# Four-layer graph network: normed rows, a factor copy and a scaled bias on ScalarE, with the orders of all engines redone

**Profile.** How to read it: one execution, slowest core, us unless ns; L and a number is a source line. 1 busy time by engine, 2 the same in 40 slices (tenths; PEclk the granted TensorE clock), 3 DMA queues, 4 the chain that set the end, 5 groups by cost and what they waited for, 6 DMA issues and landing times.

```text
span 993.5 us, 20310 instructions
## 1 busy us (share of the span) xinstructions
PE 915.5 (92%) x6496; PEld 838.8 (84%) x6496; DVE 888.5 (89%) x3538; ACT 744.7 (75%) x1698; POOL 327.2 (33%) x302
## 2 busy tenths in 40 slices
PE   2479999999999999999999999999999999999995
PEld 2368998898889988989989888898988999989984
DVE  4688999999999998999999999899989999998854
ACT  1457787788878778887877887787788778778764
POOL 3323343333334432323433332343323244332210
PEclk9869999999999999999999999999999999999998
DMA  5000011110101110010111101011100011100000
GB/s 159 6 17 22 23 33 33 33 33 12 33 23 32 32 32 23 20 32 22 32 32 32 30 13 32 22 32 32 32 14 30 21 32 32 32 12 12 12 12 21
DMA packets 53349, 28.27 MB, mean 28 GB/s; under 512 B 2464, under 2 KB 53024, under 8 KB 53152
## 3 DMA queue, kind: packets, MB, share of 16 engines
q1 hardware_dynamic: 53280, 27.55, 9.4%
HBM read 19.15 MB, written 8.39 MB: 28 GB/s over the span
## 4 chain that ended last, share of the span: by engine, by line
DVE 39%; PE 34%; ACT 21%; issue 4%; SPq 1%; POOL 1%; DMA 0%; DVEq 0%; ACTq 0%
ACT xh L427 9%; DVE cc L670 5%; PE bank_a L849 4%; DVE st L598 4%; PE bank_c L855 3%; ACT drt L525 3%; PE bank_a L855 3%; DVE stc L598 3%; PE bank_rb L980 2%; DVE u L638 2%; ACT z1t L518 2%; DVE t L627 2%; DVE x L647 2%; DVE vn L703 2%; DVE rn L692 2%
## 5 line engine op out<-in xcount | busy, mean ns | idle before, releaser
L862 PE MATMUL bank_conv<-c_hi,w_hi 128*128 128x264 f32 (+1 forms) x544 | 161.2, 296 | 4.4 <-DVE c_lo L621 4.4
L385 POOL TENSOR_TENSOR x2b<-x,b_bc 128x512 f32<-128x512 f32 x32 | 41.2, 1289 | 352.7 <-DVE x L831 352.7
L863 PE MATMUL bank_conv<-c_lo,w_hi 128*128 128x264 f32 (+1 forms) x544 | 156.4, 288 | 0.0
L864 PE MATMUL bank_conv<-c_hi,w_lo 128*128 128x264 f32 (+1 forms) x544 | 156.1, 287 | 0.0
L862 PEld LDWEIGHTS bank_conv<-c_hi,w_hi 128*128 128x128 f32 x544 | 102.9, 189 | 9.6 <-DVE c_lo L621 7.1
L863 PEld LDWEIGHTS bank_conv<-c_lo,w_hi 128*128 128x128 f32 x544 | 102.7, 189 | 2.4
L864 PEld LDWEIGHTS bank_conv<-c_hi,w_lo 128*128 128x128 f32 x544 | 102.5, 188 | 0.0
L598 DVE BATCH_NORM_STATS2 st<-x 128x6 f32<-128x128 f32 x384 | 83.0, 277 | 9.1 <-issue 9.0
L863 PE MATMUL bank_conv<-cs_lo,w_hi 128*128 128x256 f32 x288 | 82.2, 285 | 0.0
L862 PE MATMUL bank_conv<-cs_hi,w_hi 128*128 128x256 f32 x288 | 82.0, 285 | 0.0
L864 PE MATMUL bank_conv<-cs_hi,w_lo 128*128 128x256 f32 x288 | 81.9, 284 | 0.0
(11 more groups left out here) (211 smaller groups left out, 3055.1 us busy)
## 6 DMA issues: line engine op xcount, KB each, us to landing
x_in<-in_x SPq DMA_DIRECT2D x32, 256.0 KB, 2.9
adj_in<-in_adj SPq DMA_DIRECT2D x32, 256.0 KB, 3.2
out<-x SPq DMA_DIRECT2D x32, 256.0 KB, 2.3
w_raw<-in_conv_t SPq DMA_DIRECT2D x1, 1088.0 KB, 6.9
w_raw<-in_ih_t SPq DMA_DIRECT2D x1, 384.0 KB, 6.7
w_raw<-in_hh_t SPq DMA_DIRECT2D x1, 192.0 KB, 6.4
b_bc<-in_rows SPq DMA_DIRECT2D x2, 64.0 KB, 2.9
w<-in_w_t SPq DMA_DIRECT2D x1, 64.0 KB, 2.9
```

What stands on the lines that cost most here:

```text
L385: nc.gpsimd.tensor_tensor(x2b[:], x2[:], b2_bc[:].unsqueeze(1).broadcast_to([P, G, P]), ALU.add).then_inc(S["x2b_done"], 1)
L862: nc.tensor.matmul(dst, w_hi[:, w], hi, start=start, stop=False)
L863: nc.tensor.matmul(dst, w_hi[:, w], lo, start=False, stop=False)
L864: return nc.tensor.matmul(dst, w_lo[:, w], hi, start=False, stop=stop)
```

**Starting point.**

| what | value |
|---|---|
| time, median of three runs | 995.28 us |
| the profiled execution: time, span | 995.4 us, 993.5 us |
| PE busy | 915.5 us (92%) |
| DVE busy | 888.5 us (89%) |
| ACT busy | 744.7 us (75%) |
| POOL busy | 327.2 us (33%) |
| granted TensorE clock, mean of the span | 0.983 |
| chain that ended last, by engine | DVE 39%, PE 34%, ACT 21%, issue 4% |

**Computes.**

```python
for layer in (L0, L1, L2, L3):
    h = maximum(layernorm(x), 0); x = x + layer(h, adj)
# L0: relu(dis * (adj + I) * dis @ (h @ W.T + b)) * mask,  dis = (rowsum(adj) + 1 + 1e-8) ** -0.5
# L1: xn = layernorm(h) * gamma + beta
#     softplus(xn @ W_self + (I - s_out * adj * s_in) @ xn @ W_neigh)
# L2: d * adj * d @ (h @ weight) + bias,              d = colsum(adj) ** -0.5
# L3: conv1 (1 tap), bn, relu, conv2 (17 taps), bn, + h, relu        -> x_conv
#     s = h @ w_se.T + b_se; A = exp(-|s_n - s_m|^2)                 (mask is the adjacency)
#     x_nmp = (A * adj) @ relu(h @ w_msg.T + b_msg); GRU cell on [x_conv, x_nmp] and h
```

**Modification.** All four graphs of z1 are made by ScalarE (before: two by ScalarE, two by VectorE). ScalarE copies dlt out of PSUM (before: VectorE). ScalarE scales the first bias into a new tile bb, four operations of 128x128, and y0 is one VectorE addition of 128x512 (before: four VectorE operations that scaled and added). The order of every compute engine's list is rewritten, and for some values the step in which they are made: on TensorE the step now begins two taps before the end of the second convolution. The matmuls are the same ones. The diff, cut to its core:

```diff
 # GpSimd
+                if on[4]:
+                    pool.wait_ge(S["pind_done"], 2 * (k + 4))
+                    wait(pool, S["bb_done"], k + 3)
+                    nc.gpsimd.tensor_tensor(rsd[:], pind[:], neg_half[:], ALU.pow).then_inc(S["rsd_done"], 1)
...
 # ScalarE
+                if on[2]:
+                    act.wait_ge(S["nmq_done"], k + 2)
+                    scaled(z1, cc, q1, nmq, S["z1_done"])
...
+                if on[4]:
...
+                    act.wait_ge(S["rsd_done"], k + 4)
+                    wait(act, S["y0_done"], k + 3)
+                    for g in range(G):
+                        last = nc.scalar.activation(bb[:, g], b0_bc[:], ACT.Copy, scale=rsd[:, g:g + 1])
+                    last.then_inc(S["bb_done"], 1)
...
+                    act.wait_ge(S["l_psum"], k + 1)
+                    nc.scalar.activation(dlt[:], DLT, ACT.Copy).then_inc(S["dlt_done"], 1)
...
-                if on[3]:
-                    act.wait_ge(S["nmq_done"], k + 3)
-                    scaled(z1, cc, q1, nmq, S["z1_done"], graphs=G // 2)
...
 # VectorE
+                if on[0]:
+                    dve.wait_ge(S["r_hi_done"], k)
+                    nc.vector.tensor_tensor(pair(dr, 1, 2), both(S_ONE), pair(dr, 0, 2).bitcast(f32),
+                                            ALU.subtract).then_inc(S["r_lo_done"], 1)
                 if on[2]:
                     dve.wait_ge(S["mv1_done"], k + 2)
                     for g in range(G):
                         last = nc.vector.tensor_scalar(cc[:, g], x1[:, g], mv1[:, g, 0:1], mv1[:, g, 0:1], ALU.max, ALU.subtract)
                     last.then_inc(S["c_done"], 1)
-                if on[0]:
-                    dve.wait_ge(S["l_psum"], k)
-                    nc.vector.tensor_copy(dlt[:], DLT).then_inc(S["dlt_done"], 1)
...
-                    dve.wait_ge(S["nmq_done"], k + 2)
-                    for g in range(G // 2, G):
-                        last = nc.vector.tensor_scalar(z1[:, g], cc[:, g], q1[:, g:g + 1], nmq[:, g:g + 1], ALU.mult, ALU.add)
-                    last.then_inc(S["z1b_done"], 1)
-                if on[0]:
-                    dve.wait_ge(S["r_hi_done"], k)
-                    nc.vector.tensor_tensor(pair(dr, 1, 2), both(S_ONE), pair(dr, 0, 2).bitcast(f32),
-                                            ALU.subtract).then_inc(S["r_lo_done"], 1)
...
                     dve.wait_ge(S["w0_done"], k + 3)
-                    for g in range(G):
-                        last = nc.vector.scalar_tensor_tensor(y0[:, g], b0_bc[:], rsd[:, g:g + 1], XA[:, g], ALU.mult, ALU.add)
-                    last.then_inc(S["y0_done"], 1)
+                    dve.wait_ge(S["bb_done"], k + 3)
+                    nc.vector.tensor_tensor(y0[:], XA[:], bb[:], ALU.add).then_inc(S["y0_done"], 1)
...
 # TensorE, the end of the step
                 if on[2]:
                     pe.wait_ge(S["c1_lo_done"], k + 2)
                     taps_p(0, 9).then_inc(S["convp_done"], 1)
+                    pe.wait_ge(S["l_lo_done"], k + 2)
+                    nc.tensor.transpose(DLT, flat(dl).bitcast(f32), ident[:]).then_inc(S["l_psum"], 1)
+                    pe.wait_ge(S["ht_lo_done"], k + 2)
+                    split_product(GZ[:], W_HH + 1, ht_hi[:, q], ht_lo[:, q], True, False)
                 if on[1]:
                     pe.wait_ge(S["ht_lo_done"], k + 1)
                     split_product(GH[:], W_HH + 2, ht_hi[:, p], ht_lo[:, p], True, True).then_inc(S["gate_h_done"], 1)
                 if on[2]:
...
+                    pe.wait_ge(S["r_lo_done"], k + 2)
+                    nc.tensor.transpose(DRT, flat(dr).bitcast(f32), ident[:]).then_inc(S["r_psum"], 1)
+                if on[3]:
+                    wait(pe, S["dlt_done"], k + 2)
+                    pe.wait_ge(S["h2_done"], k + 3)
+                    per_graph(GR, lambda g: h2[:, g], lambda g: adj_t[:, (s + 2) % 4, g]).then_inc(S["a2_done"], 1)
...
+                if on[3]:
+                    pe.wait_ge(S["z2t_done"], k + 3)
+                    per_graph(XC, lambda g: z2t[:, g], lambda g: w2_sb[:]).then_inc(S["w2_done"], 1)
+                if on[2]:
+                    pe.wait_ge(S["dlt_done"], k + 2)
+                    pe.wait_ge(S["drt_done"], k + 2)
+                    nc.tensor.matmul(flat(XB), dlt[:], flat(drt), start=True, stop=True).then_inc(S["dist_done"], 1)
+                    taps_q(3, 8)
+                if on[4]:
+                    pe.wait_ge(S["z1_done"], k + 4)
+                    transposes(XA, z1).then_inc(S["z1t_psum"], 1)
+                if on[2]:
+                    pe.wait_ge(S["cs_lo_done"], k + 2)
+                    pe.wait_ge(S["pea_done"], k + 2)
+                    pe.wait_ge(S["peb_done"], k + 2)
+                    taps_r(0, 7)
```

More of the change, by code:

```diff
@@ L124, in graph_net @@
         h0t = sb("h0t", [P, G, P])
+        bb = sb("bb", [P, G, P])
         y0 = sb("y0", [P, G, P])
@@ L386, in body @@
                                             ALU.add).then_inc(S["x2b_done"], 1)
[L387 to L391, removed]
                 if isinstance(k, int) and k == -1:
@@ L396, in body @@
                     nc.gpsimd.tensor_tensor(rs2[:], pin2[:], neg_half[:, 0:G], ALU.pow).then_inc(S["rs2_done"], 1)
[L397 to L402, removed]
                 if on[3]:
@@ L410, in body @@
                     nc.gpsimd.tensor_tensor(ho[:], parity(ht[:, p], 1), pe_sb[:, 1], ALU.add).then_inc(S["ho_done"], 1)
+                    pool.wait_ge(S["pea_done"], k + 1)
+                    nc.gpsimd.tensor_tensor(he[:], parity(ht[:, p], 0), pe_sb[:, 0], ALU.add).then_inc(S["he_done"], 1)
                 if on[2]:
@@ L433, in body @@
                 if on[0]:
+                    act.wait_ge(S["cs_done"], k)
+                    nc.scalar.activation(cs_hi[:], cs[:], ACT.Copy).then_inc(S["cs_hi_done"], 1)
+                if on[2]:
+                    act.wait_ge(S["nmq_done"], k + 2)
+                    scaled(z1, cc, q1, nmq, S["z1_done"])
+                if on[-1]:
+                    act.wait_ge(S["vn_done"], k - 1)
+                    nc.scalar.activation(ne[:], vn[:], ACT.Exp, bias=gb[:, 3:4], scale=-2.0).then_inc(S["ne_done"], 1)
+                    act.wait_ge(S["ne_done"], k - 1)
+                    nc.scalar.activation(ne[:], ne[:], ACT.Ln, bias=1.0).then_inc(S["nl_done"], 1)
+                    act.wait_ge(S["nl_done"], k - 1)
+                    nc.scalar.activation(nq[:], ne[:], ACT.Exp, scale=-1.0).then_inc(S["nq_done"], 1)
@@ new lines, in body @@
+                if on[0]:
+                    act.wait_ge(S["mp_done"], k)
+                    nc.scalar.activation(msg[:], mp[:, :, 0:P], ACT.Relu).then_inc(S["msg_done"], 1)
+                if on[2]:
+                    if isinstance(k, int):
+                        act.wait_ge(S["loads_consts"], N_CONSTS * 16)
+                    act.wait_ge(S["z1t_psum"], k + 2)
+                    nc.scalar.activation(z1t[:], XA[:], ACT.Identity, bias=vec[:, 1:2], scale=vec[:, 0:1]).then_inc(S["z1t_done"], 1)
@@ new lines, in body @@
+                if on[0]:
+                    act.wait_ge(S["dist_done"], k)
+                    nc.scalar.activation(XB, XB, ACT.Exp, scale=2.0).then_inc(S["ex_done"], 1)
+                if on[3]:
+                    act.wait_ge(S["nm0_done"], k + 3)
+                    act.wait_ge(x_loaded[p], (u + 2) * 16)
+                    scaled(xh0, x_in[:, p], r0d, nm0, S["xh0_done"])
+                if on[1]:
+                    act.wait_ge(S["nm3_done"], k + 1)
+                    scaled(xh3, x3[:, s], rs3, nm3, S["xh3_done"])
@@ L434, in body @@
+                if on[0]:
                     act.wait_ge(S["a3_done"], k)
                     nc.scalar.activation(xn_hi[:], GI[:], ACT.Copy).then_inc(S["xn_hi_done"], 1)
+                if on[2]:
+                    act.wait_ge(S["w1_done"], k + 2)
+                    nc.scalar.activation(self1[:], GH[:], ACT.Copy).then_inc(S["self1_done"], 1)
+                if on[0]:
+                    act.wait_ge(S["cva_done"], k)
+                    act.wait_ge(S["cv_done"], k)
+                    nc.scalar.activation(xc_hi[:], cv[:], ACT.Relu).then_inc(S["xc_hi_done"], 1)
@@ L436, in body @@
+                if on[1]:
+                    act.wait_ge(S["ht_psum"], k + 1)
+                    nc.scalar.activation(ht_hi[:, p], XA[:], ACT.Relu).then_inc(S["ht_hi_done"], 1)
+                    act.wait_ge(S["ht_psum"], k + 1)
+                    nc.scalar.activation(ht[:, p], XA[:], ACT.Relu).then_inc(S["ht_done"], 1)
                 if isinstance(k, int) and k == -1:
@@ L478, in body @@
                         act.wait_ge(S["gate_bias"], 3)
+                    act.wait_ge(S["gr_done"], k)
+                    nc.scalar.activation(ge[:, 0], flat(GR), ACT.Exp, bias=gb[:, 0:1], scale=-1.0).then_inc(S["ge_done"], 1)
+                if on[1]:
+                    act.wait_ge(S["conv1_done"], k + 1)
```

(170 more changed lines are left out.)

158 lines of the change are left out of this document (28 added, 130 removed).

**Predicted.** The prediction took TensorE to bound the kernel (97% busy between 100 and 900 us). Some 15 us of its waits would go and about 4 us return in waits for ScalarE: 995.3 - 15 + 4 = 984 us, range 971 to 1000.

**Outcome.** Change in run time: -1.0%.

| | before | after |
|---|---|---|
| time, median | 995.29 us | 984.42 us (983.75 to 986.2) |
| ratio after / before | | 0.9896, 95% interval 0.9879 to 0.9913 |
| span of the profiled execution | 993.5 us | 984.4 us |
| PE, DVE, ACT busy | 915.5, 888.5, 744.7 us | 912.5, 832.8, 806.3 us |
| granted TensorE clock, mean | 0.983 | 0.969 |

A forecast was written before the change was run, and what follows sets the result against it.

The forecast's parts named there:

- the wait for dr: TensorE, before the transpose of dr: 12.3 us of idle time between 100 and 900 us, expected to go.
- a gain of 15 us: TensorE's idle time in the middle: 12.3 us before dr's transpose and most of 4.2 us for c_lo go.
- a loss of 4 us: TensorE in the new order: waits for ScalarE, at 90% of the step, bring back about 4 us.
- TensorE bounds the kernel: Between 100 and 900 us TensorE is busy 776.59 of 800 us (97%), VectorE 755.76, ScalarE 635.75.
- At most 23.4 us can be won in the middle: 100 to 900 us: no matmul is removed, so TensorE's 23.4 us idle are nearly all that can be won.
- Most of the wait for c_lo, 4.2 us, goes as well: TensorE before the first convolution matmul: 4.2 us of idle time with VectorE behind it, most expected to go.
- at worst 0.4 us a step: ScalarE's ordered list delays values TensorE awaits, 0.4 us in each of 32 steps: 1008 us; chance of slower 0.21.
- VectorE's relief by 1.3 us a step: VectorE loses half of z1 (0.60 us), dlt (0.28), y0's 1.12 for 0.68: 1.3 us off some 27.0 a step.
- Fill and drain keep their dependences: Start and end of the kernel, outside the middle: dependences unchanged, no term in the sum.

**Why the prediction was right, and what in it was not.**

It gave 984 us (971 to 1000) and the kernel took 984.42 us. The direction was right, and the wait for dr, which it expected to go, is half of what a step won (0.6 of 1.2 us). The closeness of the number is luck: a gain of 15 us was expected where 37 came and a loss of 4 us where some 28 came (25 where the loops return to their heads, 3 in the fill), and the two errors cancelled.

**The main cause.** In an ordinary step TensorE no longer waits at four places (before the transposes of dr, of the normed rows xh3, of the adjacency adj_in and of z1), and the step takes 27.43 us where it took 28.65, about 37 us over 31 steps. Some 25 us of that are lost again where the loops return to their heads: the excess there rose from 8.2 to 33.7 us, and most of the rise comes from where the loops lie in their engines' programs. Shifting TensorE's loop by 164 idle instructions brought the excess to 15.7 us and the changed kernel from 984.42 to 974.36 us; shifting VectorE's by 24 as well brought them to 11.0 and 968.66 us.

- *TensorE bounds the kernel and the wait for dr goes.* Right: 12.3 us of it before, none after.
- *At most 23.4 us can be won in the middle, the idle time of TensorE.* Wrong, and the step of the prediction that failed first. A matmul counts as busy up to a modelled end some 0.28 us after its start, so short waits behind small groups don't show as TensorE's idle time, or only in part. The weight loads showed them in the trace before: 17.7 us for dr, 8.3 for xh3 and 7.4 before adj_in between 100 and 900 us, 33 us at three places alone, against 23.4 us of TensorE's idle time at all places; 28 steps that each lose 1.2 us make 34. The gain was put at 15 us; ordinary steps gave 37 over the whole span. Not all of it had VectorE behind it: xh3 is made by ScalarE.
- *Most of the wait for c_lo, 4.2 us, goes as well.* Wrong: it rose to 9.8 us. It comes five times, at VectorE's return to its loop's head, and is no lack of VectorE's time: from the branch to the first statistics 4.0 us passed instead of 3.0 to 3.2. With both loops shifted 3.3 us passed, and the wait fell from 9.8 to 5.9 us. That y0, the last work before the first statistics, covers 0.68 us of the way instead of 1.12 may be part of the rest; it is not shown.
- *Waits for ScalarE, at 90% of a step, bring back about 4 us; at worst 0.4 us a step.* Wrong in kind. ScalarE is busy for 697 of 800 us, 87% (the four pieces of bb took 1.27 us a step, not 1.76), and no wait of TensorE for it reaches 0.3 us between 100 and 900 us. What came back are the returns: 9.3 us of TensorE standing still with its program's next packets under way, the 9.8 us for c_lo, and six stretches of 3.4 us at 1.2 GHz. The kernel before, with 110 idle instructions ahead of TensorE's loop and nothing else changed, showed the same: 65 instruction packets instead of 19, 13.1 us of standing still, five such stretches, and 1015.4 us. So this loss belongs to the place of the loop, not to the order or the moves as such.
- *VectorE's relief by 1.3 us a step.* Right in size for the three moves (y0 35.7 - 21.9, half of z1 19.1, dlt 8.9: 41.8 us over 32 steps), but neither it nor the order is enough by itself. With the moves alone in the old order an ordinary step took 28.87 us, more than before, and the kernel 1012.28 us: dr came in time, and TensorE then waited for z1, 0.76 to 0.82 us from start to start, as ScalarE made all of it in the old place. With the new order and the moves undone a step took 27.8 to 28.2 us and the kernel 989.71 us, with waits for m3 and dlt, both made by VectorE. So the order alone is worth some 0.65 us of the step's 1.22, and the moves give the other 0.55 only on top of it, where ScalarE's list hands z1 over in time.
- *Fill and drain keep their dependences.* The time up to the first conv1 grew from 68.8 to 72.0 us. The stretch at 1.2 GHz in which it ends lasted 34.1 us instead of 27.3; why is open.

The Trainium skill, page "Runtime: NRT & Kernel Launch", section "Instruction fetch mechanics", says that an engine's instruction store is refilled in blocks of 16 KiB and that a taken branch to a block that is no longer held forces a fetch first. The traces agree: the packets of the instruction queue q8 are 0.31 MB / 19, about 16 KB, and come at the branch back in exactly those kernels in which TensorE stands still there.

**What to carry to other kernels.**

Read the waits of the weight loads beside those of TensorE: short waits that recur in every step hide in the modelled ends of matmuls, and a step's true length is the distance between two starts of the same matmul. Check each such wait by the distance between starts: the one for dl, 8.8 us in the weight loads, cost the ordinary steps nothing. When a long loop body is rewritten, compare the instruction queue's packets and the idle time at the return to its head: here 110 idle instructions ahead of TensorE's loop made the old kernel 2% slower, and 164 there with 24 ahead of VectorE's made the new one 1.6% faster, each more than the change itself. Moving work to another engine needs its own place in that engine's list; with the same moves in the old places the ordinary step got longer, 28.87 us instead of 28.65.

**What was not expected of the hardware.**

The clock fell without a long pause. In the changed kernel TensorE stood still for about 2 us at two places some 44 us apart (VectorE's return, then its own), and in three of five trips the granted clock went to 0.50, that is 1.2 GHz, after each. The excess of the steps at the return was 5.3 to 5.4 us in the two trips without and 7.5 to 7.9 us in those with it. About 0.5 us of these 2.2 us is that TensorE stood still longer at its own return in those three trips (1.9 to 2.3 us instead of 1.5 to 1.6), so the two stretches cost a trip some 1.7 us, an estimate. With TensorE's own return repaired one such stretch was left, and its step took 31.14 us where the same step of the other trips took 30.4.

VectorE got 0.45 us a step that no move accounts for: the four operations of cc. Their groups of lines, before and after:

```profile
L670 DVE TENSOR_SCALAR cc<-x,mv 128x128 f32<-128x128 f32 x128 | 50.0, 455 | 0.1
```

```profile
L686 DVE TENSOR_SCALAR cc<-x,mv 128x128 f32<-128x128 f32 x128 | 35.7, 343 | 0.1
```

Before, GpSimd's addition `he` (ht plus pe_sb, 0.76 us) ran beside them: in 30 of 32 steps one of the four took about 0.83 us and ended just behind `he`. After, nothing of GpSimd runs beside them. In the old order with the moves alone cc took 447 ns, in the new order with the moves undone 343 ns. The Trainium skill, page "SBUF — State Buffer", section "SBUF: two separate sides", says that VectorE and GpSimd share a pair of ports that one holds for a whole instruction; the rows fit that, but `he` was not moved by itself.
